# Fourteen small weight loads: issued by ScalarE behind the routing's exponentials instead of by SyncE ahead of the part stores

## The edit

The fourteen loads and their wait for the eighth constant move from SyncE's program, between the store of zeros and the part stores, to ScalarE's, right behind the exponential of L575. Sources, destinations and the semaphore stay as they are.

```diff
             sp.wait_ge(S["cst"], 4)
             sp.dma_start(xs_d.rearrange("(t p) d -> p t d", p=P), zeros[:, :].unsqueeze(1).broadcast_to([P, SLOTS, P])).then_inc(S["xs_zero"], 16)
-            sp.wait_ge(S["cst"], 8)
-            misc = (
-                (on_s[:, :], prefix_on),
-                (al_s, A_log.rearrange("(a p) n -> p a n", p=P)), (wg_s[:, :], W_in[:, DI:2 * DI]),
-                (wo2_s[:, :, :], W_out.rearrange("(h p) c -> p h c", p=P)),
-                (cb_s[:, :], conv_b.rearrange("(a p) -> p a", p=P)), (bdt_s[:, :], b_dt.rearrange("(a p) -> p a", p=P)),
-                (D_s[:, :], Dp.rearrange("(a p) -> p a", p=P)),
-            ) + tuple((wbc_in[:, :, r, :], W_x[:, DTR:].rearrange("(h p) c -> p h c", p=P)) for r in range(3)) \
-              + tuple((wout_s[32 * h:32 * h + DH, :, :], Wout.rearrange("(s h c) n -> h c s n", h=HPS, c=DH)[h]) for h in range(HPS))
-            for dst, src in misc:
-                sp.dma_start(dst, src).then_inc(S["w_in"], 16)
-            assert len(misc) == N_W
-
             def stack(s):
...
             act.wait_ge(S["two_i"], 1)
             act.activation(pw, pw, ACT.Exp).then_inc(S["two_o"], 1)
+            act.wait_ge(S["cst"], 8)
+            misc = (
...
+            for dst, src in misc:
+                act.dma_start(dst, src).then_inc(S["w_in"], 16)
+            assert len(misc) == N_W
```

More of the change, by code:

```diff
@@ L575, in _ @@
             act.activation(pw, pw, ACT.Exp).then_inc(S["two_o"], 1)
+            act.wait_ge(S["cst"], 8)
+            misc = (
+                (on_s[:, :], prefix_on),
+                (al_s, A_log.rearrange("(a p) n -> p a n", p=P)), (wg_s[:, :], W_in[:, DI:2 * DI]),
+                (wo2_s[:, :, :], W_out.rearrange("(h p) c -> p h c", p=P)),
+                (cb_s[:, :], conv_b.rearrange("(a p) -> p a", p=P)), (bdt_s[:, :], b_dt.rearrange("(a p) -> p a", p=P)),
+                (D_s[:, :], Dp.rearrange("(a p) -> p a", p=P)),
+            ) + tuple((wbc_in[:, :, r, :], W_x[:, DTR:].rearrange("(h p) c -> p h c", p=P)) for r in range(3)) \
+              + tuple((wout_s[32 * h:32 * h + DH, :, :], Wout.rearrange("(s h c) n -> h c s n", h=HPS, c=DH)[h]) for h in range(HPS))
+            for dst, src in misc:
+                act.dma_start(dst, src).then_inc(S["w_in"], 16)
+            assert len(misc) == N_W
             def minus_max(s):
```

## The program it belongs to

```python
xn = _layernorm(x, axis=-1)
x = x + _L0_attn_ref(xn, ...) + _L0_ffn_ref(xn, ...)   # banded attention, 16 heads of 8; 8 experts, top 2
xn = _layernorm(x, axis=-1)
x = x + _L1_attn_ref(xn, ...) + _L1_ffn_ref(xn, ...)   # selective scan, 16 states; fp4-quantised gated FFN

# _L0_attn_ref
scores = jnp.einsum('bhid,bhjd->bhij', q, k) * scale
scores = jnp.where(band[None, None], scores, neg)       # |i - j| <= 64
out = jnp.einsum('bhij,bhjd->bhid', jax.nn.softmax(scores, axis=-1), v) @ Wout + bout
# _L0_ffn_ref: routing
attn = jax.nn.softmax(q[..., :, None] * k[..., None, :], axis=-1)
logits = jnp.einsum('bsej,bsj->bse', attn, v).reshape(-1, E)
top_logits, idx = jax.lax.top_k(logits, TOP_K)
# _L1_attn_ref
u = jax.nn.silu(conv(xs) + conv_b)
delta = jnp.clip(jax.nn.softplus(dt_raw @ W_dt + b_dt), DT_MIN, DT_MAX)
h = jnp.exp(delta * -jnp.exp(A_log)) * h + delta * u * B ;  y = (h . C) + u * D     # step by step in time
out = y * jax.nn.silu(res) @ W_out
```

## Where the time went without the edit

| What | Value |
|---|---|
| time, median of 3 runs | 365.34 us (364.96 to 365.56) |
| the profiled execution's own time | 367.68 us |
| its span, slowest core (core 6) | 366.0 us; the other cores 354.3 to 363.9 |
| mean granted clock of that core | 0.868 |
| busy on that core: PE, DVE, ACT, POOL | 257.4, 229.2, 160.2, 125.0 us |
| DMA, queue of SyncE (q1) | 26.98 MB in 23824 packets |
| DMA, queue of ScalarE (q10) | 0.20 MB in 416 packets |

### One profiled run, no edit

One profiled execution on the slowest core, in us unless ns is written; L12 is line 12 of the kernel. 1 busy time (PEld: TensorE's weight loads), 2 busy tenths in 40 slices (PEclk: granted clock), 3 DMA queues, 4 the chain that ended last, 5 costly groups with the idle time before them and its releaser, 6 DMA issues.

```text
span 366.0 us, 5654 instructions; the slowest of 8 cores (354.3 to 366.0 us)
## 1 busy us (share of the span) xinstructions
PE 257.4 (70%) x2005; PEld 164.3 (45%) x2005; DVE 229.2 (63%) x471; ACT 160.2 (44%) x242; POOL 125.0 (34%) x140
## 2 busy tenths in 40 slices
PE   0890475399298999999989998982800656766565
PEld 0460153267175777786767784431300233322122
DVE  2468288655025533337852569456859569999994
ACT  1270065157235444440246643637571784433450
POOL 7200544021000000004433100019965999977500
PEclk9996555599779999999999999996875596999999
DMA  6877998204823411111111000069510334300001
GB/s 170 208 225 118 202 258 257 59 22 119 148 47 71 85 32 39 30 29 45 43 26 32 13 3 0 0 86 175 144 57 0 104 132 110 104 17 1 0 0 29
DMA packets 25291, 29.63 MB, mean 81 GB/s; under 512 B 4652, under 2 KB 18412, under 8 KB 24420
## 3 DMA queue, kind: packets, MB, share of 16 engines
q1 hardware_dynamic: 23824, 26.98, 30.6%
q0 software_dynamic: 1024, 2.10, 2.1%
q10 hardware_dynamic: 416, 0.20, 0.3%
HBM read 23.11 MB, written 6.16 MB: 80 GB/s over the span
## 4 chain that ended last, share of the span: by engine, by line
PE 41%; DVE 13%; issue 9%; DMA 6%; ACT 6%; POOL 1%; SPq 0%; DVEq 0%; ACTq 0%; POOLq 0%
PE ps L943 8%; DVE w1T L1403 5%; PE ps L957 4%; DMA sres<-sorted_x_d 4%; PE ps L864 3%; PE ps L848 3%; PE ps L850 2%; PE ps L950 2%; PE ps L1059 2%; PE ps L827 2%; PE ps L976 2%; PE ps L832 2%; PE ps L871 2%; DMA qs<-b_d 2%; DVE w1T L1409 1%
## 5 line engine op out<-in xcount | busy, mean ns | idle before, releaser
L604 ACT ACTIVATE pt<-ps 128x1024 f32<-128x1024 f32 x32 | 32.3, 1023 | 42.3 <-PE ps L850 42.3
L530 POOL TENSOR_TENSOR w2T<-du,qs 128x512 f32<-128x512 f32 x32 | 40.8, 1276 | 0.0
L848 PE MATMUL ps<-mask_k,identb 128*128 128x256 bf16 x128 | 32.7, 288 | 10.6 <-DMA qs<-maxp_d 9.8
L519 POOL DMA_INDIRECT x_in<-sorted_y_d,slot x8 | 7.7, 961 | 94.8 <-DMA sorted_y_d<-sres 84.1
L1250 DVE TENSOR_REDUCE negmax<-ps 128x4 f32<-128x768 f32 x32 | 29.8, 954 | 11.4 <-PE ps L832 8.3
L691 ACT ACTIVATE ps<-delta,A_s 128x512 f32<-128x512 f32 x32 | 22.1, 691 | 31.9 <-DVE w1T L1403 31.5
L530 POOL TENSOR_TENSOR x_in<-du,qs 128x512 f32<-128x512 f32 x16 | 20.5, 1281 | 43.9 <-DMA qs<-b_d 41.1
L1059 PE MATMUL ps<-w1T,ident 128*128 128x512 f32 x44 | 23.5, 660 | 16.6 <-DVE w1T L1409 16.6
L505 POOL DMA_INDIRECT sorted_x_d<-xn,slot x16 | 15.7, 983 | 55.9 <-DVE slot L1215 25.5
L850 PE MATMUL ps<-qs,ks 76*128 76x128 bf16 x256 | 32.6, 227 | 0.0
L691 ACT ACTIVATE ps<-w1T,A_s 128x512 f32<-128x512 f32 x32 | 21.1, 686 | 20.7 <-DVE carried L1395 20.4
(11 more groups left out here) (265 smaller groups left out, 550.0 us busy)
## 6 DMA issues: line engine op xcount, KB each, us to landing
qs<-b_d SPq DMA_DIRECT2D x32, 256.0 KB, 3.6
w1T<-in_w1T SPq DMA_DIRECT2D x2, 1408.0 KB, 21.1
ks<-k_parts_d SPq DMA_DIRECT2D x36, 72.0 KB
qs<-q_parts_d SPq DMA_DIRECT2D x12, 192.0 KB
sorted_x_d<-zeros SPq DMA_DIRECT2D x1, 1472.0 KB, 9.0
w2T<-in_w2T SPq DMA_DIRECT2D x2, 512.0 KB, 26.8
sorted_y_d<-u SPq DMA_DIRECT2D x4, 256.0 KB, 2.3
k_parts_d<-w1T SPq DMA_DIRECT2D x3, 288.0 KB, 3.0
```

The lines of the kernel that those rows point to most:

```text
L530: pool.tensor_tensor(dBu[g][k % RING], du[:, g, h * HALF:(h + 1) * HALF], bs[k % B_RING], ALU.mult).then_inc(S[("dBu0_r", "dBu1_r")[g]], 1)
L604: act.activation(pt[i % 2][:, :, :, :], bank(2 * (i % 2), 2), ACT.Exp, scale=float(DH) ** -0.5).then_inc(S["p_r"], 1)
L848: pe.matmul(o, identb[:, :], mask_k[:, :], start=True, stop=False)
```

## On the chip

Slower: a run takes 2.0% more time than it did.

The kernel after takes 372.27 us (median of 5 runs, 371.15 to 378.72) beside 365.56 us before (median of 5). The ratio is 1.020, with a 95% interval of 1.0125 to 1.0275: slower by about 2%. It was forecast at 364.4 us.

The account below looks back on a forecast made before the run. The prediction took TensorE to be bound by transfers where the change acts. From 365.34 us it took off 2 for the stacks' earlier start and added 1 for the moved transfers: about 364.3, predicted as 364.4 us, range 361.3 to 368.0.

Parts of the forecast that it names:

- ScalarE itself is free there until the mask copies.: Around 35 us, behind the routing's last exponential, ScalarE was taken as free until its mask copies; no size given.
- TensorE is bound by transfers where the change acts.: From 35 to 40 us TensorE is busy 0.23 us of 5, while the DMA engines are 0.95 busy.
- The part stores stand behind the weights, and the stacks start 2 us earlier.: From 15 to 20 us, weights costing 2.8 us of DMA time hold the part stores; stacks gain 2 us.
- The moved transfers cost 1 us of the path.: Around 35 us, the moved 2.8 us of DMA time falls beside stacks and expert weights; 1 us is charged.
- The way to the other side, 368.1 us: Stacks start no earlier, 2.8 us lands before stacks and row maxima: about 368.1 us; slower by over 0.2% had chance 0.35.
- The delay is passed on to the expert stage.: Last scatters wait for the attention's exponentials, 18.4 us in all, and the expert stage waits for the scattered rows.

## Afterwards

### Why the prediction was wrong

The main cause of the loss is that ScalarE was held by issuing the loads. One load of W_x took 16.8 to 19.1 us to hand over, the first mask copy slipped from 42.9 to 59.4 us (median of the cores), and TensorE, which needs the copies from its fourth score tile on, stood for 14.6 us on core 6. Holding ScalarE for as long in the old kernel, with no load moved, made it slower by 1.2% (0.5 to 1.9%). Taking the hold away but leaving the loads in the same stretch left 0.4% (0.0 to 0.8%, seven of them behind the mask copies) or 0.6% (0.2 to 0.9%, GpSimd issuing all of them, in fewer packets), of a change that cost 2.0% (1.25 to 2.75%). How the rest splits between the hold and the traffic is not settled within these intervals.

The delay along the path: 16.5 us at the first mask copy and 15.0 us at the last one (56.9 to 71.9 us, medians), of which the old wait for the row maxima (7.6 to 9.8 us on the eight cores) was given back, as TensorE now came too late to wait for them. That leaves some 5 to 7 us. The second scores started 7.1 us later, the last scatter 7.6 us, the expert stage 7.9 us, and the kernel took 6.7 us more.

- *"ScalarE itself is free there until the mask copies."* This is the step that failed. ScalarE had no arithmetic to do from 34 to 44 us, but issuing is work in its program, and it is in order. The prediction charged the fourteen issues nothing; they took 25.7 us on core 6. The trace of before already held the warning: SyncE stood 5.07 us in the issue of the very first small load, right behind the store of 1.47 MB of zeros, and 25.35 us in three issues of expert weights (w2T).
- *TensorE is bound by transfers where the change acts.* Only in part. The second scores waited 9.8 us for the row maxima on core 6, but these were ready at 56.28 us, and SyncE, still issuing weights, handed them over 6.7 us later, at 62.94 us. An issuer stood in this path before the change too.
- *The part stores stand behind the weights, and the stacks start 2 us earlier.* Half true. On core 6 the first store was issued at 18.65 instead of 20.57 us, but the last one at 23.57 against 23.43 us; SyncE was free from 21.13 us on, so it waited for the last part to be made. Over the cores the stacks began 0.8 us earlier (23.4 against 24.2 us, medians), and nothing of it reached the first score, at 40.2 us instead of 40.1. In the four other kernels from which the loads had left this place the first score began at 39.0 to 39.7 us, so at most about 1 us of the 2 came back there. The prediction had named this limit, and took 2 us nevertheless.
- *The moved transfers cost 1 us of the path.* Not contradicted: with ScalarE not held, 0.4 and 0.6% are 1.4 to 2.1 us, within 0 to 3.5 us. But the prediction gave no reason for taking 1 us of its 2.8, and a part of the cost came by a way that it did not name: in these two kernels SyncE handed over the row maxima at 62.6 and 63.6 us instead of 61.1, and the second scores started at 69.8 us in both instead of 67.5 (medians).
- *The way to the other side, 368.1 us: the stacks start no earlier, and 2.8 us of transfers fall in front of them and of the row maxima.* Its first half came true at the first scores. Its price did not: it counted transfer time alone and left out the issuer, so that the direction was right and the cause another.
- *The delay is passed on to the expert stage.* This held: 7.6 us at the last scatter are 7.9 us at the first expert matmul.

Why the issue took so long is read from the queues. From 33 to 62 us on core 4 of the changed kernel, ScalarE's queue (q10) moved 2187 packets and SyncE's (q1) 2352, but 0.35 MB against 5.50 MB:

```profile
q1 hardware_dynamic: 2352, 5.50, 81.7%
q10 hardware_dynamic: 2187, 0.35, 7.9%
```

From 35 to 40 us ScalarE's queue moved no packet, though seven loads had been handed over by 37.8 us. In the four stretches of 5 us from 40 to 60 us it moved 94, 139, 591 and 610 packets beside SyncE's 120, 132, 483 and 828. In this stretch the two queues advance nearly packet for packet: as long as SyncE's packets were long (a mean of 6.3 KB from 40 to 45 us), few of either went, and when they were short (1.4 KB from 55 to 60 us), many. So the short packets of the small weights wait their turn behind long ones, and the issuer waits for its queue. The Trainium skill, "DMA: Bandwidth & Descriptors", section "Queues, rings and completion order", says that each engine goes round its queues by the packet; the trace agrees, with 2187 packets beside 2352. With SyncE kept quiet behind the stacks, the longest issue fell to 8.6 to 10.1 us on seven cores and 5.6 us on the eighth; with the last seven loads issued from 57.7 us on, 19 us behind the first seven, the same three W_x loads took 1.42 us. That an issue stands until earlier packets of its queue are gone is a reading of these three; how much a queue takes before its issuer stands was not measured.

The same page of the Trainium skill, section "Issuing engines are not separate DMA queues", says that the time a sequencer takes to start a transfer is usually small beside the transfer. Here one issue was not: 18.2 us on core 4 to hand over 32 KB.

Moving the loads to SyncE behind the stacks did not help either: the kernel was 1.4% slower (1.0 to 1.8%), as SyncE then stood up to 9.1 us in one issue (4.0 to 9.1 us over the eight cores), its expert weights went out at 53.09 us on the slowest core, and the row maxima queued behind them.

### What to carry to other kernels

A transfer's issue is an instruction in the issuer's program. Before moving loads to an engine, ask what that engine does next and what its queue is sharing the DMA engines with at that time: here a run of loads with many short packets, beside a queue full of long ones, held ScalarE for 25.7 us. Put such loads where the issuer's next work is far off, or where the DMA engines have room, as they had here ahead of the part stores (without the loads they stood idle on core 6 from about 17.4 to 19.4 us). Look for the same in the kernel as it is: a small urgent transfer, here the row maxima, that stands in one program behind bulk loads waits for their issue; no run here moved it. And an earlier store is worth nothing if the last of its group, which the reader waits for, is set by its producer.

### What the runs showed of the hardware that was not expected

- One issue on ScalarE stood 16.8 to 19.1 us over the eight cores, where the first seven of the same run took 0.35 to 1.21 us each; on SyncE one stood 4.0 to 9.1 us when it had the loads, and in the kernel before one of its own expert loads stood 14.1 to 20.0 us.
- GpSimd issued the same fourteen loads in the same stretch in 9.2 us (34.35 to 43.58 us on core 6), about 0.6 to 0.8 us each, and did not stand in any. They made 480 packets on its queue, and 2624 on ScalarE's.
- The granted clock did not decide it: it was 0.50 from 45 to 60 us on core 6 in both kernels, whether TensorE was busy 12.16 or 1.06 us of the 15.
